# Merge phases of a graph network: the edge tile copied by ScalarE, sums stored by step number, readers gather their blocks

## What was changed

ScalarE walks the steps too. It loads the edge positions, waits for the gathers, and copies the edge tile of each step to a ring of 8 (`placed_rows`), from which TensorE reads at a fixed place. The rings of `same` and of the product banks have 8 places too, VectorE adds a step three behind its comparison, and the ring of sums has 16. SyncE alone stores the sums, four steps a transfer, at the place given by the step number. The table has 781 x 256 rows. In the sort phase ScalarE turns the starts of the node tiles around, writes them to DRAM and reads them back, and the path phase makes of them an index `g.where`: for each chunk and partition the block of 16 rows in the table. The readers gather their blocks through it by GpSimd's indirect DMA. GpSimd's scatters of records are spread over the chunks, 3 a chunk in the first norm phase and 5 in the second.

```diff
+            act.wait_ge(start_flipped, 1)
+            for b in range(NB):
+                last = nc.scalar.copy(flipped[:, NB - 1 - b:NB - b], ps_n[0][:, b:b + 1])
+            last.then_inc(flip_copied, 1)
+            act.wait_ge(flip_copied, 1)
+            with nc.allow_non_contiguous_dma(reason="some small words, once"):
+                act.dma_start(dr["ends"].rearrange("(b p) -> p b", p=P), flipped[:, :]).then_inc(ends_stored, 16)
+                act.wait_ge(ends_stored, 16)
+                tiles = CH // SPAN
+                at = NB * P - 1 - NTILES
+                for a in range(tiles):
+                    column = dr["ends"][at + a:at + a + tiles * (CHUNKS - 1) + 1:tiles]
+                    act.dma_start(ends[a * J:(a + 1) * J, :],
+                                  column.unsqueeze(0).to_broadcast([J, CHUNKS])).then_inc(ends_loaded, 16)
...
-            step(nc.vector.scalar_tensor_tensor(slack[:, :], path.node[:, :], 1.0, edge[:, :], ALU.add, ALU.add))
-            step(nc.vector.tensor_tensor(slack[:, :], slack[:, :], ends[:, :], ALU.mult))
-            step(nc.vector.scalar_tensor_tensor(to[:, :], edge[:, :], float(NTILES), slack[:, :], ALU.add,
-                                                ALU.subtract))
-            nc.vector.tensor_scalar(path.out_row[:, :], to[0:1, :], float(SPAN), None, ALU.mult)
+            dve.wait_ge(ends_loaded, 16 * (CH // SPAN))
+            nc.vector.tensor_scalar(g.where[:, :], ends[:, :], float(SPAN // J), sort.block_row[:, :], ALU.mult,
+                                    ALU.add)
...
+RING = 16
+GROUP = 4
+GROUPS = -(-STEPS // GROUP)
 def over_steps(eng, body):
...
+    for s in range(RING):
+        body(s, s, s)
+    with eng.Fori(1, STEPS // RING) as g16:
+        for k in range(RING):
+            body(RING * g16 + k, k, RING + k)
+    for s in range(STEPS // RING * RING, STEPS):
...
+DEPTH = 8
+LAG = 3
...
-        x = s.sb("x", [P, LEAD + (ETILES + 1) * W])
-        same = s.sb("same", [P, 4, SPAN])
-        sums = s.sb("sums", [P, 8, 2, W])
+        x = s.sb("x", [P, (ETILES + 1) * D])
+        placed_rows = s.sb("placed_rows", [P, DEPTH, LEAD + W])
+        same = s.sb("same", [P, DEPTH, SPAN])
+        sums = s.sb("sums", [P, RING, 2, W])
...
-        same_made, product_made, summed = s.sem("same_made"), s.sem("product_made"), s.sem("summed")
-        stored = [s.sem(f"stored{k}") for k in range(8)]
+        placed, same_made = s.sem("placed"), s.sem("same_made")
+        product_made, summed = s.sem("product_made"), s.sem("summed")
+        stored = [s.sem(f"stored{q}") for q in range(RING // GROUP)]
...
+        @block.scalar
+        def _(act):
+            act.wait_ge(ready, 1)
+            for s in range(STEPS):
+                if s % AHEAD == 0:
+                    _, loaded = nc.values_load_multi_w_load_instructions(path.edge_row[0:1, s:s + AHEAD],
+                                                                         engines=(mybir.EngineType.Activation,))
+                    at = [nc.s_assert_within(v, 1, ETILES, skip_runtime_bounds_check_because="the path phase "
+                                             "clips them") for v in loaded]
+                    act.wait_ge(arrived, nc.s_assert_within(loaded[AHEAD - 1], 1, ETILES))
+                if s >= DEPTH:
+                    act.wait_ge(product_made, s - DEPTH + 1)
+                nc.scalar.copy(placed_rows[:, s % DEPTH, LEAD:LEAD + D],
+                               x[:, ds(at[s % AHEAD] * D, D)]).then_inc(placed, 1)
         @block.vector
         def _(dve):
-            nc.vector.memset(x[:, 0:LEAD + W], 0.0)
+            nc.vector.memset(placed_rows[:, :, 0:LEAD], 0.0)
             if degree:
-                nc.vector.memset(x[:, LEAD + W:].rearrange("p (t w) -> p t w", w=W)[:, :, D:W], 1.0)
+                nc.vector.memset(placed_rows[:, :, LEAD + D:LEAD + W], 1.0)
             nc.vector.memset(sums[:, :, :, :], 0.0).then_inc(ready, 1)
             dve.wait_ge(ready, 1)
             dve.wait_ge(iota_made, 1)
             def choose(s, k, age):
-                if age >= 4:
-                    dve.wait_ge(product_made, s - 3)
-                nc.vector.tensor_scalar(same[:, k % 4, :], iota[:, :], path.local[:, ds(s, 1)], None,
+                if age >= DEPTH:
+                    dve.wait_ge(product_made, s - DEPTH + 1)
+                nc.vector.tensor_scalar(same[:, k % DEPTH, :], iota[:, :], path.local[:, ds(s, 1)], None,
                                         ALU.is_equal).then_inc(same_made, 1)
             def add(s, k, age):
                 dve.wait_ge(product_made, s + 1)
                 if age >= 1:
                     dve.wait_ge(summed, s)
-                if age >= 8:
-                    dve.wait_ge(stored[k], 2 * (s - k))
-                nc.vector.scalar_tensor_tensor(sums[:, k, :, :], sums[:, (k + 7) % 8, :, :], path.goes_on[:, ds(s, 1)],
-                                               ps[k % 4][:, :, LEAD:LEAD + W], ALU.mult,
-                                               ALU.add).then_inc(summed, 1)
+                if age >= RING and k % GROUP == 0:
+                    dve.wait_ge(stored[k // GROUP], s - k)
+                nc.vector.scalar_tensor_tensor(sums[:, k, :, :], sums[:, (k + RING - 1) % RING, :, :],
+                                               path.goes_on[:, ds(s, 1)], ps[k % DEPTH][:, :, LEAD:LEAD + W],
+                                               ALU.mult, ALU.add).then_inc(summed, 1)
             def body(s, k, age):
                 choose(s, k, age)
-                if age >= 2:
-                    add(s - 2, (k + 6) % 8, age - 2)
+                if age >= LAG:
+                    add(s - LAG, (k + RING - LAG) % RING, age - LAG)
             over_steps(dve, body)
-            for s in (STEPS - 2, STEPS - 1):
-                add(s, s % 8, s)
+            for s in range(STEPS - LAG, STEPS):
+                add(s, s % RING, s)
         @block.tensor
         def _(pe):
             pe.wait_ge(ready, 1)
             for s in range(STEPS):
-                k = s % 8
-                if s % AHEAD == 0:
-                    _, loaded = nc.values_load_multi_w_load_instructions(path.edge_row[0:1, s:s + AHEAD],
-                                                                         engines=(mybir.EngineType.PE,))
-                    at = [nc.s_assert_within(v, 1, ETILES, skip_runtime_bounds_check_because="the path phase "
-                                             "clips them") for v in loaded]
-                    pe.wait_ge(arrived, nc.s_assert_within(loaded[AHEAD - 1], 1, ETILES))
+                k = s % DEPTH
+                pe.wait_ge(placed, s + 1)
                 pe.wait_ge(same_made, s + 1)
-                if s >= 4:
-                    pe.wait_ge(summed, s - 3)
                 for h in range(2):
-                    last = nc.tensor.matmul(ps[k % 4][:, h, 0:LEAD + W], same[:, k % 4, h * P:(h + 1) * P],
-                                            x[:, ds(at[s % AHEAD] * W, LEAD + W)], start=True, stop=True)
+                    last = nc.tensor.matmul(ps[k][:, h, 0:LEAD + W], same[:, k, h * P:(h + 1) * P],
+                                            placed_rows[:, k, :], start=True, stop=True)
                 last.then_inc(product_made, 1)
-        def put(eng, kind, odd):
-            for s in range(odd, STEPS, 2):
-                k = s % 8
-                if s % 4 == odd:
-                    _, rows = nc.values_load_multi_w_load_instructions(path.out_row[0:1, s - odd:s - odd + 4],
-                                                                       engines=(kind,), min_val=0,
-                                                                       max_val=(2 * NTILES - 1) * SPAN)
-                eng.wait_ge(summed, s + 1)
-                eng.dma_start(table[ds(rows[s % 4], SPAN), :].rearrange("(p t) d -> p (t d)", t=2),
-                              sums[:, k, :, :].rearrange("p t d -> p (t d)")).then_inc(stored[k], 16)
-            for k in range(odd, 8, 2):
-                eng.wait_ge(stored[k], 16 * len(range(k, STEPS, 8)))
         @block.sync
         def _(sp):
-            put(sp, mybir.EngineType.SP, 0)
-        @block.scalar
-        def _(act):
-            put(act, mybir.EngineType.Activation, 1)
+            for q in range(GROUPS):
+                n = min(GROUP, STEPS - q * GROUP)
+                k = q % (RING // GROUP) * GROUP
+                sp.wait_ge(summed, q * GROUP + n)
+                sp.dma_start(table[q * GROUP * SPAN:(q * GROUP + n) * SPAN, :].rearrange("(i p t) d -> p i (t d)",
+                                                                                         i=n, t=2),
+                             sums[:, k:k + n, :, :].rearrange("p i t d -> p i (t d)")
+                             ).then_inc(stored[q % (RING // GROUP)], 16)
+            for q in range(RING // GROUP):
+                sp.wait_ge(stored[q], 16 * len(range(q, GROUPS, RING // GROUP)))
 DEEP = 4
```

(125 more changed lines are left out.)

## What the kernel has to compute

```python
x = layernorm(x + L0(x, edge_index))          # x: 100000 x 64, 50000 edges, sorted by dst
x = layernorm(x + L1(x, src, dst, etype, weight))

def sage_conv(x, src, dst, Wl, bl, Wr, n):    # L0 has two, each with a layer norm and relu
    agg = segment_sum(x[src], dst, n)
    deg = segment_sum(ones, dst, n)
    return agg / maximum(deg, 1) @ Wl.T + bl + x @ Wr.T

# L1: the message of an edge is node_feats[src] * norm, summed over (etype, dst),
# multiplied by the matrix of its relation (64 x 64) and summed over relations;
# relu, plus relu(node_feats @ res_w.T + res_b), then a batch norm over the nodes
```

## Baseline

| what | value |
| --- | --- |
| time, median of 3 (lowest, highest) | 4050.5 us (4042.45, 4052.34) |
| profiled execution, its own time | 4045.79 us |
| its span in the profile | 4044.1 us |
| PE matmul busy | 3128.6 us (77%) |
| VectorE (DVE) busy | 2929.4 us (72%) |
| ScalarE (ACT) busy | 874.5 us (22%) |
| GpSimd (POOL) busy | 2429.3 us (60%) |
| product of the merge, L921: PE busy, idle before it | 1406.0 us, 239.2 us |
| comparison of the merge, L883: DVE busy | 888.3 us |
| sum of the merge, L892: DVE busy, idle before it | 803.4 us, 207.3 us |
| gathers of merges 1 and 2, of merge 3 | 782 of 947 ns, 391 of 948 ns |
| DMA moved, mean | 709.91 MB, 176 GB/s |

### One profiled run, no edit

One profiled execution on the slowest core, in us unless ns is written; L12 is line 12 of the kernel. 1 busy time (PEld: TensorE's weight loads), 2 busy tenths in 40 slices (PEclk: granted clock), 3 DMA queues, 4 the chain that ended last, 5 costly groups with the idle time before them and its releaser, 6 DMA issues. The chain is left out here.

```text
span 4044.1 us, 98756 instructions
## 1 busy us (share of the span) xinstructions
PE 3128.6 (77%) x21948; PEld 2592.3 (64%) x22044; DVE 2929.4 (72%) x8419; ACT 874.5 (22%) x1455; POOL 2429.3 (60%) x2442
## 2 busy tenths in 40 slices
PE   4888884888885766888878887677765888878675
PEld 2555553777775666777778887455554777763375
DVE  7777774888888976888879998111114888889697
ACT  0333331000004650000014443233330000003254
POOL 0577775777745766777737720677776777720163
PEclk7999997999998878999999999777786999999898
DMA  2444442666658983444457774566655444449696
GB/s 59 137 145 154 142 145 66 127 125 125 125 116 299 414 319 107 124 124 124 126 182 242 246 242 157 171 184 186 183 177 87 124 124 122 123 127 415 250 347 231
DMA packets 621760, 709.91 MB, mean 176 GB/s; under 512 B 127124, under 2 KB 482860, under 8 KB 621320
## 3 DMA queue, kind: packets, MB, share of 16 engines
q1 hardware_dynamic: 327240, 452.01, 33.2%
q10 hardware_dynamic: 218016, 199.54, 14.3%
q0 software_dynamic: 76128, 54.08, 8.9%
HBM read 340.20 MB, written 365.04 MB: 174 GB/s over the span
## 5 line engine op out<-in xcount | busy, mean ns | idle before, releaser
L921 PE MATMUL m_ps<-m_x,m_same 128*128 x9372 | 1406.0, 299 | 239.2 <-DVE m_same L883 89.8
L921 PEld LDWEIGHTS m_ps<-m_x,m_same 128*128 128x128 f32 x9372 | 1250.5, 200 | 395.0 <-issue 352.0
L892 DVE SCALAR_TENSOR_TENSOR m_sums<-m_sums,early_goes_on,m_ps 128x128 f32<-128x128 f32 (+1 forms) x2343 | 803.4, 343 | 207.3 <-PE m_ps L921 178.6
L883 DVE TENSOR_SCALAR m_same<-m_iota,early_local 128x256 f32<-128x256 f32 x2343 | 888.3, 379 | 26.2 <-PE m_ps L921 21.1
L867 POOL DMA_INDIRECT m_x<-z,early_src x782 | 740.5, 947 | 238.7 <-issue 158.2
L1449 POOL DMA_INDIRECT re_xg<-x,re_src x424 | 401.1, 946 | 310.4 <-DVE re_src L1457 181.4
L985 POOL DMA_INDIRECT recs<-g_rec,g_posidx x391 | 412.1, 1054 | 245.7 <-issue 130.4
L751 POOL DMA_INDIRECT sorted<-g_rec,so_place x391 | 383.9, 982 | 277.1 <-DVE so_place L699 161.3
L867 POOL DMA_INDIRECT m_x<-msg,early_message x391 | 370.5, 948 | 119.3 <-issue 61.0
L1472 DVE TENSOR_TENSOR re_m<-re_ps_o,re_weight 128x128 f32<-128x128 f32 x212 | 61.8, 292 | 479.4 <-PE re_ps_o L1505 447.4
L1760 POOL TENSOR_TENSOR fi_a<-fi_a,fi_xin 128x1024 f32<-128x1024 f32 (+1 forms) x49 | 118.2, 2414 | 330.0 <-DMA fi_xin<-x 268.9
(11 more groups left out here) (241 smaller groups left out, 5224.8 us busy)
## 6 DMA issues: line engine op xcount, KB each, us to landing
sums<-m_sums SPq DMA_DIRECT2D x782, 64.0 KB
sums<-m_sums ACTq DMA_DIRECT2D x780, 64.0 KB
sums<-m_sums SPq DMA_DIRECT2D x391, 65.0 KB
sums<-m_sums ACTq DMA_DIRECT2D x390, 65.0 KB
n_tin<-sums SPq DMA_DIRECT2D x48, 520.0 KB
so_xf<-in_x_dram SPq DMA_DIRECT2D x48, 512.0 KB
z<-so_zl SPq DMA_DIRECT2D x48, 512.0 KB
lin<-so_zl SPq DMA_DIRECT2D x48, 512.0 KB
```

The source lines that it names most:

```text
L883: nc.vector.tensor_scalar(same[:, k % 4, :], iota[:, :], path.local[:, ds(s, 1)], None, ALU.is_equal).then_inc(same_made, 1)
L892: nc.vector.scalar_tensor_tensor(sums[:, k, :, :], sums[:, (k + 7) % 8, :, :], path.goes_on[:, ds(s, 1)], ps[k % 4][:, :, LEAD:LEAD + W], ...
L921: last = nc.tensor.matmul(ps[k % 4][:, h, 0:LEAD + W], same[:, k % 4, h * P:(h + 1) * P], x[:, ds(at[s % AHEAD] * W, LEAD + W)], start=Tru ...
```

## Expected

The prediction took the gathers, 489 us a merge phase, as the bound, 505 us with landing and last steps. 4050 - 123 (three merges) + 8 (start) + 15 (readers) = 3950 us, 8 in 10 between 3895 and 4015.

## Measured

Faster: a run takes 3.0% less time than it did.

The changed kernel takes 3930.06 us (median of 4 runs, 3924.28 to 3931.03), against 4048.54 us for the kernel before (4 runs, 4042.45 to 4052.34). The ratio is 0.9703, 95% interval 0.9686 to 0.972: 118.5 us less.

What follows compares the result with a forecast made beforehand.

Steps and rivals of the forecast that it cites:

- The stop should be hidden: Merge phases: moving TensorE's 1.05 us load stop per 16 steps to ScalarE hides it; 41 us less per phase, 123 for three.
- Eight buffers between the engines: Merge phases: eight product buffers instead of four, with the moved load, keep TensorE's 1.05 us stop from reaching VectorE.
- A step should cost about 0.53 us, then the gathers' clock ends the phase: Merge phases: 781 steps take 414 us, but 391 gathers at 1.25 us take 489 us and end the phase.
- the 16 us forecast: End of a merge phase: about 4 us of landing and about 12 us for last steps and last store.
- The price at the start: Start of the sort: flipping the starts and their DRAM round trip on ScalarE's queue adds an estimated 8 us.
- The readers: Three readers: one more POOL transfer a chunk to fetch blocks; first norm phase stays bound by bytes; 15 us allowed.
- The rival, one store queue that carries less than 122 GB/s: Merge stores: one queue below 122 GB/s makes VectorE wait for ring slots, about 4150 us; slower was given 0.08.

## Review

### Why the prediction was right, and where its steps were not

The forecast was 3950 us in a range of 3895 to 4015, faster; measured were 3930 us. The main cause of the gain is that TensorE's queue no longer loads the edge positions into registers. With that load and the reads in place put back on TensorE and all else kept as changed, the kernel took 4080.9 us; with the copy by ScalarE it takes 3930.1. The load is a stop of about 1 us in every 16 steps before the change (16 steps in 10.22 us, 1.05 of them idle), during which VectorE runs out of products; 49 stops of 1.05 us are 51 us a phase, of which 44 came back. ScalarE, idle in these phases before, takes the same kind of load in 1.3 us, and runs ahead far enough to hide it. The granted clock in merge 1 goes from 0.96 to 0.99 along with it.

What moved to ScalarE is the load together with the wait for the gathers and the reads at a place held in a register, and no run separates them. The trace points at the load: before the change TensorE's long waits for gathers stand at the starts of the phases (11.9, 23.3 and 13.1 us), and at the other stops it sat idle for 1.0 to 1.4 us, about the 1.14 us that the load takes.

**"The stop should be hidden": right.** The merge phases fell from 549, 544 and 548 us to 505, 503 and 502 us, by 132 us; 123 us were forecast, with 505 us a phase after the change.

**"Eight buffers between the engines" as part of the reason: wrong.** With four buffers and the add two steps behind, but with the copy, the kernel takes 3927.9 us, the same; and eight buffers with the load on TensorE give 4080.9 us. It is where the load stands, with its wait and its reads, that counts, and not the depth of the rings.

**"A step should cost about 0.53 us, then the gathers' clock ends the phase": wrong in the step, right in the end of the phase, with luck in it.** The 0.53 us and the 10.22 us were read at 3598 to 3608 us, behind the last gather of merge 3, which starts at 3571.5 us. The steps never reached 0.53 us. While GpSimd gathers, a step takes 0.624 us (2565 products in 400 us of merge 1, four a step): comparisons that overlap the latter part of a gather instruction are stretched from 0.35 to 0.55 us and end just after it, so that two steps fall into one gather of 1.25 us. Without gathers TensorE is the next limit: its 64 products of 16 steps took 9.17 us in the very stretch that the forecast read, 0.573 us a step without the stop.

The gathers do end the phase as forecast: before the last group of steps TensorE sat idle for 2.1, 2.6 and 0.8 us in the three merges of the changed kernel, while ScalarE waited for the last gathers (6.4 us in merge 1) and then copied. But 781 steps at 0.624 us are 487 us, and 390 times 1.25 us, from the first gather to the last, are 488 us. The forecast took the steps to be 75 us faster than the gathers; they have no such room, and the sum came out only because the stretched steps keep just the pace of the gathers; that was luck. From the start of a phase's last gather to the next stage it took 17.4, 14.7 and 14.0 us, against the 16 us forecast. With every second gather left out, the step stayed at 0.62 us as long as gathers were issued, though edge tiles came in twice as fast, and it went to 0.556 us once they stopped; the kernel took 3867.7 us.

**The price at the start, 8 us forecast: measured 14.1 us.** No row of the trace before gave the 8 us. ScalarE writes the turned starts at 100.1 us, waits for them, and issues eight loads from 109.4 to 117.7 us; its first copy of the sort phase starts at 117.8 us, against 105.1 us before. The waiting copies hold TensorE, and the stage ends later by about as much; that the one follows from the other was not tried alone.

**The readers, 15 us allowed: measured 2 us**, of which 7.7 us more in the first norm phase, 1.3 us more in the second norm phase with the messages, 7.0 us less in the statistics and final phase. The gain over the forecast is the sum of these: 9 us from the merges, 13 us from the readers, less 6 us from the start, 16 of the 20 us between 3950 and 3930; the rest is no larger than the spread of the runs.

**The rival, one store queue that carries less than 122 GB/s: did not come.** The 122 GB/s held the gathers too: in merge 1 before, the two store queues carried 51.95 MB in 536.5 us, 97 GB/s. After the change the one queue carried 52.0 MB in 493 us, 105 GB/s, and all queues together 132. Yet the grouped stores had a price in another place: with the load on TensorE and rings of four, the kernel took 4154.0 us with them and 4042.1 us with one-step transfers from two queues. With the copy in place the grouping has no price that shows: 3930.1 us with it and 3927.7 us with one step a transfer, both from one queue. The Trainium skill, in "DMA: Bandwidth & Descriptors", section "Issuing engines are not separate DMA queues", says that DMAs issued by several engines run on the same 16 DMA engines, and that issuing from more of them saves only issue time; no run here changes the number of queues alone.

What stays open: how the grouped stores slow a TensorE that loads registers. The register load is longer with them (1.41 us, against 1.28), which is 19 us for 147 loads; the other 93 us go with a granted clock of 0.87 instead of 0.96, at which steps with TensorE as the limit are longer. That the longer stops lower the clock was not tried by itself, and which of the two, the grouping or the single queue, brings the price is not known either. Nor is it known why the load took 1.60 us with the deep rings. That kernel is itself slower than before, so the 151 us between it and the changed kernel hold such a part too. Two kernels that store one step a transfer put the gain without it at 114 us: 4042.1 us with the load on TensorE, rings of four and two store queues, 3927.7 us with the copy by ScalarE, rings of eight and one queue.

### What to carry to other kernels

Look at what the queue of the pacing engine does besides its arithmetic: register loads and waits are not in its busy time, but a stop of 1.05 us in every 16 steps was here the source of a gain of 3%. Give them to an engine with nothing to do, even at the price of a copy (0.24 us a step on ScalarE), before deepening rings. And do not count on VectorE's undisturbed pace where GpSimd issues indirect DMAs beside it: read the pace from a stretch in which GpSimd works too (0.62 us a step here, against 0.53).

### What the runs showed of the hardware that was not expected

- A comparison of 128 x 256 fp32 on VectorE takes 0.35 us alone and up to 0.56 us when it starts 0.5 to 0.7 us into a GpSimd indirect DMA instruction of 0.94 us, and ends 0.1 us after it; one that starts in the first 0.4 us is not touched, nor is a sum that reads PSUM (0.35 us). Means of the comparison: 431 ns with gathers, 348 ns without.
- A load of 16 registers on TensorE's queue took a median of 1.14, 1.28, 1.41 or 1.60 us, by the stores and rings around it; on ScalarE's queue 1.3 us, 1.2 us with one step a transfer, or 1.0 us with the rings of four (1019 ns). The Trainium skill, in "DMA: Bandwidth & Descriptors", section "Latency and other measured facts", has about 0.6 us as the floor of such a load, and no load here came below 1.0 us.
- Transfers of four steps from one queue, in place of one step from two queues, cost 112 us where TensorE loads registers; where ScalarE does, grouping alone made 2 us, less than the spread of the runs. The cause is open.
